# A cross-attention block whose first two chunks are opened by hand, with interleaved weight columns

**Profile.** One profiled execution on the slowest core, in us unless ns is written; L12 is line 12 of the kernel. 1 busy time (PEld: TensorE's weight loads), 2 busy tenths in 40 slices (PEclk: granted clock), 3 DMA queues, 4 the chain that ended last, 5 costly groups with the idle time before them and its releaser, 6 DMA issues.

```text
span 367.1 us, 6189 instructions
## 1 busy us (share of the span) xinstructions
PE 349.7 (95%) x2270; PEld 272.2 (74%) x2270; DVE 240.5 (66%) x415; ACT 172.9 (47%) x224; POOL 79.6 (22%) x71
## 2 busy tenths in 40 slices
PE   7979979899999999999999999999999999979996
PEld 7755456388758895788768886789768875769896
DVE  4893585578856894588665894788657863383441
ACT  2576416554556355643565536645554454521320
POOL 7489200810060003500150005300150020002000
PEclk9999999999999999999999999999999999999999
DMA  7871331156105730364124720462225501420101
GB/s 251 291 208 52 86 88 60 50 102 152 59 33 124 157 96 27 107 117 119 58 87 99 167 60 30 115 133 81 73 94 115 135 3 50 106 29 2 57 2 57
DMA packets 25749, 34.25 MB, mean 93 GB/s; under 512 B 6091, under 2 KB 15103, under 8 KB 25471
## 3 DMA queue, kind: packets, MB, share of 16 engines
q1 hardware_dynamic: 24432, 31.95, 33.6%
q10 hardware_dynamic: 1039, 1.37, 1.1%
q0 software_dynamic: 256, 0.63, 0.6%
HBM read 7.93 MB, written 4.19 MB: 33 GB/s over the span
## 4 chain that ended last, share of the span: by engine, by line
PE 84%; DVE 8%; DMA 4%; ACT 2%; issue 1%; SPq 0%; DVEq 0%; ACTq 0%
PE ps L976 25%; PE ps L915 23%; PE ps L929 9%; PE ps L944 6%; PE ps L831 5%; PE ps L1006 5%; PE ps L805 5%; PE ps L845 4%; DMA x<-in_x 3%; DVE neg_max L606 2%; PE ps L854 1%; DVE xt_lo L696 1%; DVE h_lo L661 1%; ACT probs L510 1%; DVE xt_lo L593 1%
## 5 line engine op out<-in xcount | busy, mean ns | idle before, releaser
L510 ACT ACTIVATE probs<-ps 77x1024 f32<-77x1024 f32 x64 | 61.8, 1016 | 60.1 <-PE ps L1006 59.9
L976 PE MATMUL ps<-w_hi,h_hi 128*128 128x256 f32 x256 | 75.9, 296 | 2.5 <-DVE h_lo L661 2.2
L976 PE MATMUL ps<-w_hi,h_lo 128*128 128x256 f32 x256 | 72.2, 282 | 0.0
L976 PE MATMUL ps<-w_lo,h_hi 128*128 128x256 f32 x256 | 72.1, 282 | 0.0
L530 ACT ACTIVATE h_full<-ps,par 128x512 f32<-128x512 f32 x64 | 43.5, 688 | 48.8 <-PE ps L915 48.7
L976 PEld LDWEIGHTS ps<-w_hi,h_hi 128*128 128x128 f32 x256 | 48.3, 189 | 20.9 <-issue 15.9
L606 DVE TENSOR_REDUCE neg_max<-ps 128x8 fp32r<-128x616 f32 x64 | 48.0, 794 | 10.0 <-PE ps L845 9.9
L976 PEld LDWEIGHTS ps<-w_lo,h_hi 128*128 128x128 f32 x256 | 48.3, 189 | 0.1
L976 PEld LDWEIGHTS ps<-w_hi,h_lo 128*128 128x128 f32 x256 | 48.3, 189 | 0.0
L915 PE MATMUL ps<-x2t_hi,w_hi 128*128 128x512 f32 x128 | 40.9, 400 | 0.7 <-ACT h_full L530 0.7
L355 POOL TENSOR_TENSOR var_eps<-mv,eps 128x4 f32<-128x4 f32 x8 | 1.8, 221 | 183.2 <-DVE mv L582 183.2
(11 more groups left out here) (96 smaller groups left out, 517.6 us busy)
## 6 DMA issues: line engine op xcount, KB each, us to landing
q_stack<-qt_hi SPq DMA_DIRECT2D x64, 128.0 KB, 2.8
x<-in_x SPq DMA_DIRECT2D x8, 512.0 KB, 3.4
q_stack<-qt_lo SPq DMA_DIRECT2D x32, 128.0 KB, 2.6
out<-x SPq DMA_DIRECT2D x7, 512.0 KB, 2.9
h_full<-o_raw SPq DMA_DIRECT2D x14, 128.0 KB, 2.6
h_lo<-o_raw SPq DMA_DIRECT2D x14, 128.0 KB, 2.6
h_full<-max_inv SPq DMA_DIRECT2D x7, 256.0 KB, 4.3
h_lo<-max_inv SPq DMA_DIRECT2D x7, 256.0 KB, 4.7
```

The lines of the kernel that those rows point to most:

```text
L510: act.activation(probs[0:NK, g % PTR, :, :], PAIR[g % 2][0:NK], ACT.Exp, scale=SCALE).then_inc(S["exp_ready"], 1)
L976: last = pe.matmul(BANK[CD[s]][:, q * D:(q + 1) * D], h[a][:, f, (2 * s + q) * P:(2 * s + q + 1) * P], w2[w][:, f, :], start=(f == 0 and q ...
```

**Starting point.**

| | before |
|---|---|
| median of 3 runs (lowest to highest) | 369.01 us (368.22 to 371.51) |
| profiled execution: time / span | 368.89 / 367.1 us |
| TensorE matmul busy | 349.7 us (95%) |
| VectorE / ScalarE / GpSimd busy | 240.5 / 172.9 / 79.6 us |
| granted TensorE clock, mean | 0.998 of full speed |
| chain that ended last | TensorE 84%, VectorE 8%, DMA 4%, ScalarE 2% |

**Reference program.**

```python
# x: (4, 1024, 256), ctx: (4, 77, 256); 16 heads of 16, DFF = 1024, all float32
q  = layernorm(x, ln_q_g, ln_q_b) @ Wq.T
kv = layernorm(ctx, ln_kv_g, ln_kv_b) @ Wkv.T          # k and v
attn = softmax((q @ k.T) * 16 ** -0.5)                  # per head
x = x + (attn @ v) @ Wo.T + bo
h = silu(x @ W1.T + b1)
out = x + h @ W2.T + b2
```

**Patch.**

- The columns of Wq and of Wkv's key half are interleaved by ScalarE on the chip, so that a query tile's 128 rows already stand in the order of the stacked tile. Stacking takes one transfer for a whole tile: six for a chunk's queries rather than twelve, and three for the keys rather than twelve: nine in all. The order of head pairs in the stacked tiles changes with it (`slot`).
- The first two phases are written out on every engine; the loop and what follows keep their code. Scores of the second chunk stand among the pair scores and values of the first; their two halves go to banks C and D, and the maximum of each half is a reduction of its own.
- In these two chunks the maxima of pairs 0 and 1 are added by matmuls from the turned maxima (`first_pairs`), without a transfer. The turned maxima have a bank of their own.
- Spreading the first keys and normalising the second chunk move from VectorE to GpSimd; splitting W1 and W2 moves behind the first chunk's exponentials; the spreading of `pick` stands ahead of other ScalarE work.
- One more up projection tile of the first chunk (and two earlier ones) stand ahead of the third chunk's projection; the order of the up tiles and third chunk's scores changes with that.

```diff
-            for g in range(QPT):
-                eng.dma_start(k_rows_v[stacked(r), :, g, :], f32(k_split[source][32 * g:32 * g + 32, :, :])
-                              ).then_inc(S[loaded], 16)
+            eng.dma_start(k_rows[stacked(r), :, :], f32(k_split[source][:, :, :])).then_inc(S[loaded], 16)
+
+        def stack_queries(eng, r, s, t):
+            eng.dma_start(f32(q_stack_v[stacked(r), :, t, :]), f32(qt[s][:, t, :])
+                          ).then_inc(S["q_stack_loaded"], 16)
+        def slot(g):
+            return g % QPT * KT + g // QPT
...
         # gpsimd
             norm(FIRST)
+            pool.wait_ge(S["mask_ready"], 1)
+            for t in range(KT):
+                pool.wait_ge(S["kd_hi_ready"], t + 1)
+                spread_keys(0, (t,))
             norm(SECOND)
+            pool.wait_ge(S["xt_ps"], upto(FIRST, KT, KT))
+            for q in range(QT):
+                pool.tensor_scalar(xn[:, q, :], xs[1][:, q, :], mv[:, q, 0:1], rstd[:, q:q + 1],
+                                   ALU.subtract, ALU.mult).then_inc(S["xn_ready"], 1)
+            pool.wait_ge(S["k_loaded"], 48)
+            choose_keys(0)
...
         # scalar
+            act.wait_ge(S["wq_loaded"], 16)
+            interleave("wq_cols_ready", wq_cols, wq_raw)
...
+            for g in range(NP):
+                exps(FIRST, g)
...
+            for w, raw, name in ((w2, w2_raw, "w2"), (w1, w1_raw, "w1")):
+                act.wait_ge(S[name + "_loaded"], 16)
+                act.activation(w[0][:], raw, ACT.Copy).then_inc(S[name + "_hi_ready"], 1)
...
         # tensor
+            def scores_by_bank(c, q, t):
+                n = KT * q + t
+                if n == 0:
+                    pe.wait_ge(S["q_lo_ready"], upto(c, KT, KT))
+                else:
+                    pe.wait_ge(S["max_half_ready"], n)
+                half_scores(CD_BANKS[0], q, t, 0).then_inc(S["s_half_ps"], 1)
+                if n > 0:
+                    pe.wait_ge(S["max_ready"], upto(c, QT * KT, n))
+                half_scores(CD_BANKS[1], q, t, 1).then_inc(S["s_ps"], 1)
...
+            def first_pairs(core):
+                pe.wait_ge(S["q_stack_loaded"], upto(core, Q_DMAS * 16, Q_DMAS * 16))
+                if core[1] == 0:
+                    pe.wait_ge(S["k_stack_ready"], core[0] + 1)
+                for g in range(SENT):
+                    for e in range(2):
+                        half = slice(HALF * e, HALF * e + HALF)
+                        pe.matmul(PAIR[g][0:NK, e, :], k_stack[half, slot(g), :], q_stack[half, slot(g), :],
+                                  start=True, stop=False, tile_position=(HALF * e, 0), skip_group_check=True)
+                pe.wait_ge(S["mt_ready"], upto(core, 1, 1))
+                for g in range(SENT):
+                    for e in range(2):
+                        r = NP * e + g
+                        last = pe.matmul(PAIR[g][0:NK, e, :], ident[0:H, r:r + 1].broadcast_to([H, NK]), neg_max_t,
+                                         start=False, stop=True, skip_group_check=True)
+                    last.then_inc(S["st_ps"], 1)
...
+            first_pairs(FIRST)
+            project_q(SECOND, CD_BANKS, (0,))
+            pair_scores(FIRST, 2)
+            pair_scores(FIRST, 3)
+            project_v(3, BANK["A"])
+            project_q(SECOND, CD_BANKS, (1,))
+            values(FIRST, 0)
+            pair_scores(FIRST, 4)
+            pair_scores(FIRST, 5)
+            scores_by_bank(SECOND, 0, 0)
+            values(FIRST, 1)
...
+            values(FIRST, 3)
+            turn_o(0)
+            turn_o(1)
+            scores_by_bank(SECOND, 2, 1)
...
+            turn_max(SECOND, BANK["C"])
+            keep_busy(PAIR[1][:, 0, :], 4)
+            first_pairs(SECOND)
+            project_o(FIRST, CD_BANKS, (0,))
...
+            values(SECOND, 3)
+            turn_x(THIRD, TURNED, 0)
+            turn_x(THIRD, TURNED, 1)
+            up_tile(FIRST, 3)
+            project_q(THIRD, PROJ)
+            for q in range(QT):
+                up_tile(FIRST, 4 + q)
+                scores(THIRD, q, True)
+            turn_max(THIRD, TURNED[0])
```

More of the change, by code:

```diff
@@ L52, in step, with known @@
     return i + u // 2, u % 2
-def first(c):
-    return c is not None and isinstance(c[0], int) and c == (0, 0)
+def known(c, *chunks):
+    return isinstance(c[0], int) and c in chunks
 def beyond_first(c, n, k):
@@ L261, in part1, with send_max @@
                     sp.dma_start(xs[u][:], x_d[i * 2 + u]).then_inc(x_loaded[u], 16)
-                if core is not None and not first(core):
-                    if second(core):
-                        sp.wait_ge(S["w2_lo_ready"], 1)
+                if core is not None:
                     gather_o(core, 0)
                     gather_o(core, 1)
[L268 to L278, removed]
+                i, u = down
+                if isinstance(i, int) and i * 2 + u == NC - 1:
+                    for s in range(2):
+                        q = slice(2 * s, 2 * s + 2)
+                        sp.wait_ge(S["y_ready"], upto(down, 2, s + 1))
+                        sp.dma_start(out_d[i * 2 + u][:, q, :], x2[u][:, q, :]).then_inc(out_stored[u], 16)
+                else:
+                    sp.wait_ge(S["y_ready"], upto(down, 2, 2))
+                    sp.dma_start(out_d[i * 2 + u], x2[u][:]).then_inc(out_stored[u], 16)
+            def send_max(c, g):
+                sp.dma_start(f32(q_stack[3:P:HALF, slot(g), :]), f32(neg_max_t[g:H:NP, :])
+                             ).then_inc(max_row_loaded[g], 16)
             def part2(tail, front, up, new_batch):
-                if tail is not None and not first(tail):
+                if tail is not None:
                     gather_o(tail, 2)
@@ L290, in part2 @@
                     return
[L291 to L306, removed]
+                sp.wait_ge(S["st_ps"], upto(tail, NP, NP))
@@ L312, in _ @@
-            part2(None, FIRST, None, True)
+                    send_max(front, g)
+            sp.wait_ge(S["pick_spread"], 1)
+            sp.wait_ge(S["kd_hi_ready"], KT)
+            stack_keys(sp, 0, 0, "k_loaded")
+            stack_keys(sp, 1, 0, "k_loaded")
+            sp.wait_ge(S["kd_lo_ready"], KT)
+            stack_keys(sp, 2, 1, "k_loaded")
+            sp.wait_ge(S["q_zeroed"], 1)
+            for t in range(KT):
+                sp.wait_ge(S["q_hi_ready"], t + 1)
+                stack_queries(sp, 0, 0, t)
+                stack_queries(sp, 2, 0, t)
@@ new lines, in _ @@
+            for t in range(KT):
+                sp.wait_ge(S["q_lo_ready"], t + 1)
+                stack_queries(sp, 1, 1, t)
+            sp.wait_ge(S["mt_ready"], upto(FIRST, 1, 1))
+            for g in range(SENT, NP):
+                send_max(FIRST, g)
+            sp.wait_ge(S["q_hi_ready"], upto(SECOND, KT, KT))
+            sp.wait_ge(S["q_lo_ready"], upto(SECOND, KT, KT))
+            for t in range(KT):
+                sp.wait_ge(S["st_ps"], upto(FIRST, NP, QPT * (t + 1)))
+                for r, s in ((0, 0), (2, 0), (1, 1)):
+                    stack_queries(sp, r, s, t)
@@ L313, in _ @@
+            sp.wait_ge(S["mt_ready"], upto(SECOND, 1, 1))
+            for g in range(SENT, NP):
+                send_max(SECOND, g)
+            sp.wait_ge(S["x2_ready"], upto(FIRST, 2, 2))
+            sp.dma_start(xs[0][:], x_d[2]).then_inc(x_loaded[0], 16)
+            sp.wait_ge(S["w2_lo_ready"], 1)
+            gather_o(SECOND, 0)
+            gather_o(SECOND, 1)
+            part2(SECOND, THIRD, FIRST, True)
             phases(sp, part1, part2)
@@ L368, in lo, with spread_keys @@
                 pool.tensor_tensor(dst, raw, hi, ALU.subtract).then_inc(S[done], 1)
-            def spread_keys(b):
-                for t in range(KT):
+            def spread_keys(b, ts=(0, 1)):
+                for t in ts:
                     kd = f32(k_split[0][:, t, bass.ds(b * NK, NK)])
@@ new lines, in _ @@
+            projected_v(1)
+            turned_hi(SECOND, CD_BANKS)
+            projected_v(2)
+            act.wait_ge(S["wq_cols_ready"], KT)
+            for g in range(NP):
+                if g == PTR - 1:
+                    act.wait_ge(S["wo_lo_ready"], 1)
+                exps(FIRST, g)
+                if g == 1:
+                    projected_v(3)
+            act.wait_ge(S["o_raw_ready"], upto(FIRST, QT, 2))
+            for j in (2, 3):
+                act.wait_ge(S["pv_ps"], upto(FIRST, QT, j + 1))
+                act.activation(o_raw[:, j, :], BANK[AB[j % 2]], ACT.Copy).then_inc(S["o_raw_ready"], 1)
@@ L497, in part1 @@
+            for g in range(NP):
+                exps(SECOND, g)
+                if g == 4:
+                    turned_x2(FIRST, CD_BANKS)
             def part1(core, down, nxt, prev):
                 if core is None:
-                    turned_x2(prev)
+                    if prev is not None:
+                        turned_x2(prev, AB_BANKS)
                     return
-                if first(core):
```

(197 more changed lines are left out.)

455 lines of the change are left out of this document (194 added, 261 removed).

**Predicted.** TensorE bounds the unchanged steady loop; the gain lies in the opening, where TensorE, VectorE and ScalarE take turns. Sum: 9.5 + 2 - 1.5 = 10 us, so 369 - 10 = 359 us, 80% range 354 to 365.

**Effect.** Run time went up by 0.86%.

| | before | changed |
|---|---|---|
| median of 4 runs each | 369.59 us | 373.90 us |
| lowest to highest | 368.22 to 371.51 | 372.66 to 374.95 |
| ratio | | 1.0086 (95% interval 1.0049 to 1.0124) |
| profiled execution: time / span | 368.89 / 367.1 us | 374.75 / 372.9 us |

The change made the kernel 0.9% slower. The 10 us expected in the opening are not there, and some 4 us are lost just behind it, where TensorE waits and then runs at a lower clock.

What follows compares the result with a forecast made beforehand.

Steps and rivals of the forecast that it cites:

- The 10 us expected in the opening: Up to the first down projection at 86.95 us: 9.5 + 2 - 1.5 = 10 us earlier.
- nothing behind it changes: Behind the first down projection: no change in time, so 369 - 10 = 359 us.
- the earlier start: First chunk's chain: spreads and normalisation to GpSimd count 2 us, maxima rows replaced by accumulating matmuls about 2 us.
- The overlap of the second chunk's scores: Scores start near 35 us, not 42.84; second chunk's exponentials about 9 to 10 us forward, including 4 us from above.
- The second chunk's maxima rows: Second chunk, opening: the saving of a maxima transfer comes once more, 2 us.
- The end of the opening: Late weight splits give perhaps 1 to 2 us back, as does VectorE's third-chunk queue with less TensorE work to hide under.
- The other side as predicted: First up projection: loaded GpSimd delivers weights late, TensorE idles some 15 us, ending at 374 us; slower by over 1%: 0.05.
- The larger stacking transfers: Stacking of queries and keys: nine larger transfers replace twelve off the path and count as zero.

Runs made afterwards that it cites:

- another execution: Profiled run of the changed kernel with VectorE's second-chunk inverse and first split of h moved ahead of the third chunk's low queries; 366.92 us, ratio 0.9920.

**Why the prediction was wrong.**

The prediction was 359 us: 10 us gained by the first down projection and nothing lost behind it. Measured were 373.9 us: the first down projection began at 86.94 us, where it was 86.95 before, and 4.2 us were lost behind it.

**The main cause of the slower time** is one instruction's place in VectorE's order. The hand-written opening put the inversion of the second chunk's last sums behind the third chunk's low queries, first maxima and the first split of h. It ran at 80.66 us instead of 76.53, so the spreading of the inverses landed at 90.2 us, TensorE waited 2.4 us before the second chunk's output projection, the granted clock then fell to half (0.50 from 94 to 96 us), and that projection took 4.64 us instead of 2.88. With that one line alone moved ahead of the low queries the kernel took 368.58 us, 0.9960 of before against 1.0086 for the change, and the stretch from the third chunk's turned maxima to the end of this projection went from 10.46 us to 6.30, where it was 6.31 before the change. The prediction counted that stretch as unchanged ("nothing behind it changes") without reading in which order the new VectorE program reaches the work that the loop's first phase needs.

**The missing 10 us, the earlier start.** Predicted: the first exponentials 4 us earlier, 2 from the work moved off VectorE and 2 from the maxima row that needs no transfer. Measured: 1.3 us in the profiled execution, in which the clock was granted at 0.52 from 12 to 15 us, and 3.4 us in another execution with the same code up to there and full clock (27.75 us against 31.10). Of these 3.4, 1.8 lie ahead of the turned maxima (25.80 us against 27.61) and 1.5 between them and the exponentials. The size was nearly right; no run takes back one of the two alone. GpSimd took 4.85 us for the second chunk's normalisation, where VectorE took 1.30, but TensorE waited only 0.4 us for it.

**The overlap of the second chunk's scores** is the step that failed most. Predicted: scores near 35 us, and the second chunk's exponentials 9 to 10 us earlier, 4 of them from the start and so 5 to 6 from the overlap. Measured: scores at 36.54 us, 6.3 earlier, but the maxima found from them were turned at 51.48 us, where it was 52.00 before. In the other execution, with the same code up to there and full clock at the start, they were turned at 49.41, 2.6 us earlier after first exponentials that were 3.4 earlier. So the overlap gave nothing: an earlier start of the scores was taken for an earlier end. TensorE works in order, and scores that must wait for VectorE's maxima stood ahead of the first chunk's last values, which ended at 43.87 us, 1 us later than before. From there to the turned maxima it took 7.61 us rather than 9.10, though five of the eight groups of scores were already done. The kernel with the inverse and the first split of h both moved ahead of the low queries took 0.9920 of before; with the first chunk's last values also put ahead of three of these groups, the maxima were turned and the exponentials came 1.6 us earlier and the kernel took 0.9844, with intervals that touch. That the last groups, which stand among the first chunk's turned and divided outputs, keep the rest long is not shown by a run.

**The second chunk's maxima rows.** Predicted: 2 us more, a transfer saved once more. But before the change no wait for these rows shows: behind the turned maxima TensorE worked on the first chunk's output projection until 57.55 us and went on to the pair scores at once. Without the transfer the first pair scores could stand ahead of that projection, and the exponentials began 2.11 us after the turned maxima rather than 5.99. That is most of the 4.4 us by which they came earlier (53.59 us against 57.99). The projection, 3 us of TensorE's time, came due behind them instead, and at the second chunk's last values 0.8 us of the lead was left.

**The end of the opening.** Predicted: 1 to 2 us given back by the weight splits, and as much where VectorE's queue for the third chunk meets less TensorE work; the sum took 1.5 for both. Measured: all 4.4 us of the lead at the second chunk's exponentials, the third chunk's maxima being turned at 86.63 us, 86.55 before. From the one to the other it took 28.56 us before, 33.04 with the change, and 29.48 with two moves, which so gave 3.6 us back; the rest stays open, and the moved projection may be part of it. An up projection tile that needs ScalarE's table load (1.28 us) and first SiLU stood ahead of the second chunk's last values; with it behind them, on top of the inverse and the split moved, the third chunk's maxima were turned 2.1 us earlier, and the kernel went from 0.9920 to 0.9831. The Trainium skill, "ScalarE: Activation LUTs", section "What ACT_TABLE_LOAD costs", gives 1,283 ns for the load and about 1,380 ns for a drain with it; the load agrees with the 1.28 us here, but the drain does not show, since the last exponential ended at 65.29 us and the load began at 65.31. And the split of h stood between the third chunk's maxima: moved ahead together with the inverse, it took 1.6 us off the stretch from the third chunk's query projection to its turned maxima, where the inverse alone took 0.4.

**The other side as predicted** was 374 us, close to the measured 373.9, but by another way, so that the figures agree by luck: the weight splits on GpSimd ended by 55.5 us, and the first up projection that needs them ran at 62.17, held for 0.3 us by VectorE and not by the weights.

**The larger stacking transfers** were counted as zero (nine for twelve; by the code it is nine for twenty-four, twelve for the first chunk's queries and twelve for its keys). They are not the cause of the late spreading: with the inverse moved, it still stood behind four of them in the queue and came in time, and before the change four smaller ones stood there and took 2.7 us to issue, against 2.5. Elsewhere they were not tested.

So the prediction summed what left the path and took the new order's waits for small. With the inverse and the split moved the kernel took 366.9 us (0.9920 of before), with one more move 363.7 or 364.2 (0.9831 or 0.9844): the changes gave time once the orders fitted, though not the 10 us. The two last moves were not tried together.

**What to carry to other kernels.**

When a schedule is written out by hand, go through each in-order queue for work that a later stage needs with a long way to go (here 0.54 us of inversion, then two transfers with 5 us to the landing of the second): it belongs ahead of an idle wait, not behind it. A start that comes earlier is worth only what the next in-order engine lets through, so compare checkpoints along the path and not only its beginning. Count a wait of TensorE with the lower clock that may follow it: 2.4 us of waiting cost 4.2.

**What the runs showed of the hardware.**

The same instructions met different clocks in different executions. In the profiled execution of the changed kernel TensorE was idle for 1.24 us at 8 us and ran at 0.52 of full clock from 12 to 15 us; in that of the kernel with the inverse moved, whose program is the same up to there, it was idle for 0.5 us there and the clock stayed full. But there the clock fell later: TensorE was idle for 0.7 us between 41 and 43 us and ran at 0.50 from 43 to 46 us, while in the execution with both moves, idle for the same 0.7 us, the clock stayed full from 41 to 47 us. A single profiled execution of this kernel can so be 0.7 us (the second chunk's first exponential at 52.22 or 51.53 us) to 2 us (the first at 29.80 or 27.75) off at a checkpoint, and theories that differ by less are better read from the length of one stretch.
